# A token-embedding, linear-recurrence and feed-forward tower on one core: products for two values in one GpSimd operation, and a new written order of all stages

## The chip, the cores and the metric

The kernel runs on one core of a Trainium2 chip. A time is the device time of one execution in microseconds (us); the figure for a kernel is the median of its timed runs. Durations inside the kernel are from one profiled execution. PE is TensorE, DVE is VectorE, ACT is ScalarE, POOL is GpSimd, SP is SyncE, which here only issues transfers.

## What is computed

There are 8 sequences of 1024 tokens, and a hidden width of 512. Everything is float32.

```
h = W[x] + A[x] @ B                                   # embedding with a rank-16 addition
y = layernorm(h); delta = y shifted by one token - y
z = tanh((y + delta*mu_x) @ Wx1), in 5 parts of 32; m_i = z_i @ Wx2_i
r, w, k, v, g = five projections of (y + delta*m_i)   # w goes through a rank of 64 and tanh
decay = exp(-exp(w))
for each token, head (32) and key (8) by value (16):
    kv = k * v;  o = r . (S + bonus*kv);  S = S*decay + kv
o = norm of o over the 16 values, times g*sigmoid(g), @ Wo
h = h + o;  h = h + layernorm(h) @ binarised(W).T + bias
```

## The kernel before, in words

The 8192 tokens are cut into 32 blocks of 256 tokens. A block passes through some 160 small stages: its rows are gathered from the table (`gather`, L392), a transposed tail of them is turned on PE (`lora_turn`, L893, matmul L898), the low-rank addition is made (L908, added at L757), the rows are normalised (L500 to L527) and turned (L889), mixed five times (`mix_times_delta` L803 on DVE, `mix_add` L422 on POOL) and projected (L882, L968, L970). The state of the recurrence lies with 128 (head, key) pairs on the partitions in two halves, and 16 values by 256 tokens along the free axis. SP copies each value's row to all partitions that need it (`spread`, L342, two transfers a value, into a ring `vB` of VRING = 6 slots). POOL multiplies it with the keys (`key_value`, L424, operation L432, into a ring `kv` of KVRING = 4 slots). DVE runs the recurrence over it (`scan`, L829, two scans a value), and multiplies two values' states with r in place (`products`, L839). PE sums over the keys (`reduce_heads`, L1031). Then come the sum and norm of o (L858, L647, L447, L449, L1039, L652, L654, L864), the gate (L660, L454), the output projection (`proj_o`, L1047), the second norm, its turn (L889, L668, L777), the feed-forward matmuls (`ffn`, L1060), their scaling (L678), the turn back (`turn_ffn`, L1069), the last addition (L771), and the store (`store`, L684) by a transfer that ACT issues.

Each engine has its own instruction queue and works through it strictly in order. The order is the table `SCHEDULE` (L45): a row is a stage, its part, and a number that says which block it works on. `whole_run` (L143) walks the table once a turn, and in turn s a row handles block s plus its number, if there is such a block. Only the rows of one engine (the prefix: pe, dv, act, gp, sp) stand in an order to one another; between engines only semaphores do. In steady running every engine goes through its part of the table once for each block. On PE the rows' numbers run from -7 to -11, so one turn works on five neighbouring blocks: `pe_agT` on the newest, `pe_fT` on the one four blocks older.

PE writes all but the recurrence's results into four PSUM banks in turn. `fill_places` (L95) gives each fill its bank by its place in the table, and a fill waits until the bank's last content has been taken. So the table also sets which drain each matmul group waits for.

The rows `h` of a block lie in one of four buffers, `q = b.off % 4`. They are gathered, carried along, added to and stored from there. The gather of block b therefore waits for the store of block b-4:

```
wait(pool, stored[q], 16 * (b.off // 4))
for c in range(TC):
    nc.gpsimd.indirect_dma_start(h[:, q, c, :], None, tok, ...).then_inc(rows_in[q], 16)
```

`lora_turn` waits for `rows_in[q]` at PE. The store waits for the last addition `add_ffn` (L771) through the emptied bank of `fT1`.

Of the kernel before, what the change touches and what calls it, by code (L numbers as in the profile page):

```python
# [9 lines left out]
ALU = mybir.AluOpType  # L10
# [3 lines left out]
P = 128  # L14
# [12 lines left out]
TB = 256  # L27
# [3 lines left out]
VRING, KVRING, MXRING = 6, 4, 3  # L31
PAIRS = HV // 2
# [10 lines left out]


SCHEDULE = [  # L45
    ("dv_scan", 15, -25), ("pe_zr", 1, -9), ("act_f", 0, -32), ("gp_kv", 9, -34), ("dv_prod", 6, -25),
    ("sp_spread", 9, -14), ("pe_proj", 0, -9), ("act_c", 0, -30), ("dv_prod", 7, -25), ("gp_add", 1, -33),
    ("dv_ob", 0, -25), ("pe_lora", 0, -8), ("act_d", 0, -30), ("dv_scan", 0, -24), ("sp_spread", 10, -14),
    ("gp_bonus", 0, -34), ("pe_bs", 0, -10), ("dv_ob", 1, -25), ("act_f", 1, -32), ("dv_out", 0, -26), ("gp_kv", 10, -34),
    ("pe_mus", 1, -9), ("act_z", 0, -29), ("dv_zl", 0, -23), ("sp_spread", 11, -14), ("pe_w2", 0, -9), ("dv_out", 1, -26),  # L50
    ("gp_kv", 11, -34), ("act_sq", 0, -31), ("dv_scan", 1, -24), ("pe_wo", 0, -11), ("act_store", 0, -32),
    ("gp_add", 2, -33), ("dv_scan", 2, -24), ("sp_spread", 12, -14), ("pe_mus", 2, -9), ("dv_gate", 0, -24),
    ("act_th", 0, -30), ("gp_kv", 12, -34), ("dv_scan", 3, -24), ("pe_proj", 1, -9), ("dv_scan", 4, -24),
    ("sp_spread", 13, -14), ("act_zr", 0, -29), ("gp_add", 3, -33), ("pe_mus", 3, -9), ("dv_mus", 0, -23),
    ("act_c", 1, -30), ("dv_mus", 1, -23), ("pe_wo", 1, -11), ("gp_kv", 13, -34), ("dv_on", 0, -25), ("sp_spread", 14, -14),
    ("act_rg", 0, -31), ("pe_xT", 0, -8), ("dv_scan", 5, -24), ("gp_kv", 14, -34), ("act_th", 1, -30), ("dv_gate", 1, -24),
    ("pe_xT", 1, -8), ("dv_ruk", 0, -24), ("sp_zg", 0, -13), ("gp_delta", 0, -32), ("act_y", 0, -31), ("pe_red", 0, -10),
    ("dv_agl", 0, -22), ("dv_scan", 6, -24), ("act_agT", 0, -28), ("gp_kv", 15, -34), ("pe_mus", 4, -9),
    ("dv_lora", 0, -22), ("sp_spread", 15, -14), ("act_zr", 1, -29), ("pe_pv", 0, -9), ("dv_lora", 1, -22),
    ("gp_add", 4, -33), ("dv_mus", 2, -23), ("act_c", 2, -30), ("pe_pv", 1, -9), ("dv_zg", 0, -23), ("gp_mix0", 0, -32),  # L60
    ("sp_spread", 0, -13), ("pe_yT", 0, -11), ("act_t2", 0, -29), ("dv_mus", 3, -23), ("gp_kv", 0, -33),
    ("dv_prod", 0, -24), ("pe_yT", 1, -11), ("act_bs", 0, -30), ("dv_scan", 7, -24), ("sp_spread", 1, -13),
    ("pe_red", 1, -10), ("gp_kv", 1, -33), ("act_s1", 0, -28), ("dv_scan", 8, -24), ("dv_mus", 4, -23), ("pe_red", 2, -10),
    ("act_ew", 0, -29), ("gp_kv", 2, -33), ("dv_prod", 1, -24), ("sp_spread", 2, -13), ("pe_ffn", 0, -11),
    ("dv_h2", 0, -25), ("act_n1", 0, -28), ("gp_kv", 3, -33), ("dv_mus", 5, -23), ("pe_ffn", 1, -11), ("act_k", 0, -29),
    ("dv_scan", 9, -24), ("sp_spread", 3, -13), ("gp_sq", 0, -34), ("pe_z", 0, -8), ("dv_mus", 6, -23), ("act_xT", 0, -28),
    ("dv_mus", 7, -23), ("pe_red", 3, -10), ("gp_kv", 4, -33), ("act_xT", 1, -28), ("dv_scan", 10, -24),
    ("sp_spread", 4, -13), ("pe_fT", 0, -11), ("dv_h2", 1, -25), ("gp_gather", 0, -31), ("act_c", 3, -30),
    ("dv_scan", 11, -24), ("pe_fT", 1, -11), ("dv_mus", 8, -23), ("sp_spread", 5, -13), ("gp_kv", 5, -33),
    ("act_s2", 0, -31), ("pe_pg", 0, -9), ("dv_prod", 2, -24), ("act_n2", 0, -31), ("dv_prod", 3, -24), ("gp_kv", 6, -33),  # L70
    ("pe_zr", 0, -8), ("dv_mus", 9, -23), ("sp_spread", 6, -13), ("act_v", 0, -29), ("pe_var", 0, -10), ("gp_add", 0, -32),
    ("dv_scan", 12, -24), ("act_yT", 0, -31), ("dv_prod", 4, -24), ("pe_pg", 1, -9), ("gp_kv", 7, -33),
    ("dv_scan", 13, -24), ("sp_spread", 7, -13), ("act_yT", 1, -31), ("pe_mus", 0, -8), ("dv_prod", 5, -24),
    ("gp_gate", 0, -34), ("dv_yl", 0, -25), ("act_v", 1, -29), ("pe_proj", 4, -9), ("dv_yl", 1, -25), ("sp_spread", 8, -13),
    ("gp_kv", 8, -33), ("act_mx0", 0, -28), ("pe_agT", 0, -7), ("dv_scan", 14, -24),
]


# [73 lines left out]
def tower_kernel(nc, x, tok, b_tok, vecs, wx1, wx2, wr, ww1, ww2, wk, wv, wg, wo, w_ffn, w_ffn_t, out):  # L152
    ctx = ExitStack()
    with ctx:
        def sb(name, shape, dt=F32):
            return ctx.enter_context(nc.sbuf_tensor(name, shape, dt))
# [54 lines left out]
        kT = sb("kT", [P, 2, HH, TB])  # L211
# [4 lines left out]
        vB = sb("vB", [P, VRING, HH, TB])  # L216
        kv = sb("kv", [P, KVRING, HH, TB])
# [104 lines left out]
        @block.sync  # L322
        def _(sp):
            sp.dma_start(idx_i[:, :], x).then_inc(idx_in, 16)
            def rows(w):
                return w.rearrange("(k p) n -> p k n", p=P)

            sp.dma_start(vec_s[:, :], vecs).then_inc(w_vec, 16)
            sp.dma_start(bt_in, b_tok).then_inc(w_b, 16)
            sp.dma_start(wx1_s[:, :, :], rows(wx1)).then_inc(w_x1, 16)  # L330
            sp.dma_start(wx2_in, wx2.rearrange("p (m n) -> p m n", m=5)).then_inc(w_x2, 16)
            sp.dma_start(wv_s[:, :, :], rows(wv)).then_inc(w_v, 16)
            sp.dma_start(wf_t, rows(w_ffn_t)).then_inc(w_f, 16)
# [134 lines left out]
        def _(act):  # L468
# [225 lines left out]
        def _(dve):  # L694
# [118 lines left out]
            def scan(j, v):  # L813
# [303 lines left out]
```

## Time and profile before

| | us |
|---|---|
| timed runs, three | 1766.19, 1772.49, 1786.18; median 1772.49 |
| profiled execution, its own time | 1761.06 |
| its span, first to last instruction | 1759.3 |
| PE busy | 1604.5 (91% of the span) |
| DVE busy | 1517.1 (86%) |
| POOL busy | 1394.2 (79%) |
| ACT busy | 1069.3 (61%) |
| mean granted TensorE clock | 0.975 of full |

The span is 1.8 us shorter than the execution's own time. Busy time counts instructions that overlap once. A matmul's end is modelled, so PE busy says where PE was occupied, not how well. A wait is listed with the engine that waited, what released it, the sum, the count and the longest one. The chain of waits goes back from the last instruction, at each step to what released it.

### The profile page before, as it was taken

How to read it: one execution, taken by the hardware profiler on the slowest of the kernel's cores; microseconds unless marked ns; L12 is line 12 of the kernel's file. 1: busy time of each engine (PE TensorE's matmuls, PEld its weight loads, DVE VectorE, ACT ScalarE, POOL GpSimd, SP SyncE). 2: the span in 40 equal slices, each digit the busy share in tenths (PEclk: the TensorE clock that was granted, in tenths of full speed). 3: DMA queues.
4: the chain of work that ended last, by engine and by line, in shares of the span. 5: the costliest groups of instructions: out<-in, count | busy, mean ns of one | idle time of the engine just before them, and what ended most of it. 6: DMA issues, size and time to landing. Idle time of an engine off the chain costs nothing.

```text
span 1759.3 us, 28164 instructions
## 1 busy us (share of the span) xinstructions
PE 1604.5 (91%) x9504; PEld 1220.0 (69%) x9504; DVE 1517.1 (86%) x2358; ACT 1069.3 (61%) x2121; POOL 1394.2 (79%) x978
## 2 busy tenths in 40 slices
PE   2889999999999999999999999999899999999974
PEld 1667767777777777777777777677777777777752
DVE  4399989899998989899889998899889989899991
ACT  4346765666666666566666666566566656566443
POOL 4588888788888888888878888888878888878750
PEclk9899999999999999999999999999999999999997
DMA  7343445544445554344555444555434455534440
GB/s 254 69 97 73 99 110 125 118 101 87 93 102 125 125 113 101 79 97 111 125 125 110 90 90 97 114 124 125 105 70 93 107 125 125 112 81 93 92 92 24
DMA packets 169453, 184.50 MB, mean 105 GB/s; under 512 B 19424, under 2 KB 154208, under 8 KB 169184
## 3 DMA queue, kind: packets, MB, share of 16 engines
q1 hardware_dynamic: 155488, 144.95, 40.2%
q0 software_dynamic: 5120, 20.98, 4.4%
q10 hardware_dynamic: 8704, 16.78, 2.6%
q8 instruction: 78, 1.28, 0.3%
q14 instruction: 63, 0.52, 0.1%
HBM read 29.53 MB, written 16.78 MB: 26 GB/s over the span
## 4 chain that ended last, share of the span: by engine, by line
PE 55%; DMA 20%; POOL 7%; DVE 6%; issue 5%; ACT 3%; SPq 3%; POOLq 0%; DVEq 0%; ACTq 0%
PE W L882 20%; PE W L1047 12%; DMA h<-in_tok,idx_u 10%; DMA out_h<-h 5%; DMA vB<-vT 4%; PE O L1031 4%; PE W L968 4%; PE W L954 4%; POOL kv L432 3%; PE W L1060 3%; SPq L352 3%; PE W L889 3%; DVE state L829 2%; PE W L1019 2%; PE W L1011 2%
## 5 line engine op out<-in xcount | busy, mean ns | idle before, releaser
L829 DVE TENSOR_TENSOR_SCAN state<-DK,state,kv 128x256 f32<-128x256 f32 x1024 | 697.0, 731 | 19.3 <-POOL kv L432 17.6
L432 POOL TENSOR_TENSOR kv<-vB,kT 128x512 f32<-128x512 f32 x512 | 647.7, 1278 | 50.0 <-DMA vB<-vT 42.5
L422 POOL TENSOR_TENSOR mx<-mx,xT 128x1024 f32<-128x1024 f32 x160 | 349.2, 2183 | 82.1 <-DVE mx L803 82.1
L839 DVE TENSOR_TENSOR state<-state,R 128x1024 f32<-128x1024 f32 x256 | 302.9, 1203 | 0.0
L803 DVE TENSOR_TENSOR mx<-W,delta 128x512 f32<-128x512 f32 x320 | 212.5, 681 | 52.8 <-PE W L954 47.0
L1047 PE MATMUL W<-wo_s,yT 128*128 128x512 f32 x512 | 233.5, 600 | 8.6 <-POOL yT L454 8.0
L882 PE MATMUL W<-mx,wg_s 128*128 128x256 f32 x1024 | 232.5, 380 | 0.0
L882 PE MATMUL W<-mx,wv_s 128*128 128x256 f32 x1024 | 226.2, 379 | 0.0
L882 PEld LDWEIGHTS W<-mx,wg_s 128*128 128x128 f32 x1024 | 192.9, 191 | 26.0 <-issue 0.8
L882 PEld LDWEIGHTS W<-mx,wv_s 128*128 128x128 f32 x1024 | 192.1, 190 | 24.9
L1047 PEld LDWEIGHTS W<-wo_s,yT 128*128 128x128 f32 x512 | 98.6, 198 | 103.8 <-issue 92.9
L954 PE MATMUL W<-zs,wx_s 128*128 128x256 f32 x640 | 134.2, 331 | 2.9 <-ACT zs L486 1.2
L1031 PE MATMUL O<-state,head_sel 128*32 128x256 f32 x2048 | 132.8, 387 | 2.0 <-DVE state L839 2.0
L1060 PE MATMUL W<-y2T_high,wf_s 128*128 128x256 f32 x512 | 129.1, 290 | 1.4 <-DVE y2T_low L777 1.4
L1060 PE MATMUL W<-y2T_low,wf_s 128*128 128x256 f32 x512 | 125.7, 286 | 0.0
L954 PEld LDWEIGHTS W<-zs,wx_s 128*128 128x128 f32 x640 | 94.9, 189 | 38.9 <-issue 31.9
L882 PE MATMUL W<-mx,wk_s 128*128 128x256 f32 x512 | 117.8, 384 | 4.0 <-POOL mx L422 4.0
L417 POOL TENSOR_TENSOR mx<-mx,xT 128x1024 f32<-128x1024 f32 x32 | 70.6, 2207 | 60.2 <-ACT mx L563 60.2
L882 PE MATMUL R<-mx,wr_s 128*128 128x256 f32 x512 | 115.7, 379 | 0.0
L1060 PEld LDWEIGHTS W<-y2T_high,wf_s 128*128 128x128 f32 x512 | 98.0, 191 | 15.2 <-DVE y2T_low L777 14.8
L397 POOL DMA_INDIRECT h<-in_tok,idx_u x64 | 62.4, 976 | 58.0 <-DMA out_h<-h 46.8
L882 PEld LDWEIGHTS W<-mx,wk_s 128*128 128x128 f32 x512 | 96.0, 192 | 16.8 <-POOL mx L422 2.6
(111 smaller groups left out, 2901.3 us busy)
## 6 DMA issues: line engine op xcount, KB each, us to landing
vB<-vT SPq DMA_DIRECT2D x1024, 128.0 KB, 3.3
out_h<-h ACTq DMA_DIRECT2D x32, 512.0 KB, 5.1
zs<-zs SPq DMA_DIRECT2D x32, 64.0 KB, 2.5
state<-in_wx SPq DMA_DIRECT2D x1, 1280.0 KB, 9.1
wv_s<-in_wv SPq DMA_DIRECT2D x1, 1024.0 KB, 17.3
state<-in_w_ffn_t SPq DMA_DIRECT2D x1, 1024.0 KB, 22.1
state<-in_w_ffn SPq DMA_DIRECT2D x1, 1024.0 KB, 25.7
h<-in_tok,idx_u POOLq DMA_INDIRECT x64, 5.9
```

Of the source, the lines that this page charges most:

```text
L417: nc.gpsimd.tensor_tensor(mx[:, 0, :, :], mx[:, 0, :, :], xT[:, n.off % 2, :, 1:TB + 1], ALU.add).then_inc(p_mx0, 1)
L422: nc.gpsimd.tensor_tensor(m, m, xT[:, n.off % 2, :, 1:TB + 1], ALU.add).then_inc(p_add, 1)
L432: nc.gpsimd.tensor_tensor(kv[:, v % KVRING, :, :], vB[:, u % VRING, :, :], kT[:, j.off % 2, :, :], ALU.mult)\
L803: nc.vector.tensor_tensor(mx[:, (1 + a) % MXRING, 2 * i:2 * i + 2, :], w[:, :].rearrange("p (f t) -> p f t", f=2), delta[:, 2 * i:2 * i + ...
L829: ins = nc.vector.tensor_tensor_scan(state[:, v, hh, 1:TB + 1], d_t[:, hh, :], kv[:, v % KVRING, hh, :], state[:, v, hh, 0:1], ALU.mult, A ...
L839: nc.vector.tensor_tensor(s, s, R[:, :].rearrange("p (m a t) -> p m a t", m=1, a=HH).to_broadcast([P, 2, HH, TB]), ALU.mult)\
L882: ins = nc.tensor.matmul(bank, w[:, k, m * P:m * P + cols], src[:, k, :], start=(k == 0), stop=(k == KD - 1))
L954: ins = nc.tensor.matmul(w[:, g * TB:g * TB + TB], wx2_s[:, m, f0:f0 + P], zs[:, m, :], start=True, stop=True)
L968: nc.tensor.matmul(w[0:GLO, 0:TB], ww1_s[:, k, :], src[:, k, :], start=(k == 0), stop=(k == KD - 1), tile_position=(0, 0))
L1031: ins = nc.tensor.matmul(O[m // 2][NH * vi:NH * vi + NH, (m % 2) * TB:(m % 2) * TB + TB], head_sel[:, hh, 0, :], state[:, VG * m + vi, hh, ...
L1047: ins = nc.tensor.matmul(w[:, :], yT[:, m, c:TB:TC], wo_s[:, m, :], start=(m == 0), stop=(m == VT - 1))
L1060: ins = nc.tensor.matmul(w[:, g * TB:g * TB + TB], wf_s[:, k, o * P:o * P + P], y[:, k, :, :].rearrange("p c t -> p (c t)"), start=(k == 0 ...
```

## The change

There are two edits.

First, `key_value` makes the products of two values in one operation of 128x1024 elements instead of two of 128x512; the keys are read twice by a broadcast. Its semaphore `p_kv` now counts pairs (8 a block) instead of values (16), and those that wait for it count accordingly: the scan, the spread, and the copies of k and v.

```
-            def key_value(j, v):
-                if v == 0:
+            def key_value(j, u):
+
+                if u == 0:
                     emptied(pool, j, "pk")
-
-                if v % 2 == 0:
-                    wait(pool, v_scan, j.times(HV, v + 2 - KVRING))
-                u = j.times(HV, v)
-                wait(pool, vb_in[u % VRING], 32 * (u // VRING + 1))
-                nc.gpsimd.tensor_tensor(kv[:, v % KVRING, :, :], vB[:, u % VRING, :, :], kT[:, j.off % 2, :, :], ALU.mult)\
-                    .then_inc(p_kv, 1)
+                wait(pool, v_scan, j.times(HV, 2 * u + 2 - KVRING))
+                slot = j.times(HV, 2 * u) % VRING
+                for v in range(2):
+                    wait(pool, vb_in[slot + v], 32 * (j.times(HV, 2 * u) // VRING + 1))
+                at = 2 * u % KVRING
+                nc.gpsimd.tensor_tensor(kv[:, at:at + 2, :, :], vB[:, slot:slot + 2, :, :],
+                                        kT[:, j.off % 2:j.off % 2 + 1, :, :].to_broadcast([P, 2, HH, TB]), ALU.mult).then_inc(p_kv, 1)
```

```
 def spread(b, v):
-                wait(sp, p_kv, b.times(HV, v + 1 - VRING))
+                wait(sp, p_kv, (b.times(HV, v - VRING) + 2) // 2)
...
 def k_out(n, _):     (and v_out, the same edit)
-                wait(act, p_kv, n.times(HV, -HV))
+                wait(act, p_kv, n.times(PAIRS, -PAIRS))
...
 def scan(j, v):
-                dve.wait_ge(p_kv, j.times(HV, v + 1))
+                dve.wait_ge(p_kv, j.times(PAIRS, v // 2 + 1))
```

A scan of an even value thus waits until both products of its pair are there, and a slot of `vB` comes free with its pair.

Second, `SCHEDULE` is another table: 153 rows instead of 161 (8 fewer `gp_kv`), in another order, with other numbers, so that a turn of PE works on four neighbouring blocks instead of five. Two of its rows:

```
-    ("gp_kv", 8, -33), ("act_mx0", 0, -28), ("pe_agT", 0, -7), ("dv_scan", 14, -24),
+    ("sp_spread", 0, -16), ("pe_zr", 1, -11), ("act_c", 3, -39), ("dv_h2", 1, -35), ("dv_mus", 6, -33), ("pe_proj", 0, -11),
```

On PE, in a turn of the middle of the run, this stands from the turn back of the feed-forward result (L1069) to the turn of the newly gathered rows (L898, which reads `h`). `wg_s` are the weights of g, `R` is the projection r, L938 and L940 spread z, L1039 is the variance. Before:

```order
L1069 MATMUL W<-ident,fT 128x128 x8
L882 MATMUL W<-mx,wg_s 128x256 x8
L938 MATMUL W<-z_high,rank_sel 128x256
L940 MATMUL W<-z_low,rank_sel 128x256
L938 MATMUL W<-z_high,rank_sel 128x256
L940 MATMUL W<-z_low,rank_sel 128x256
L1039 MATMUL W<-yT,head_mean 128x256
L882 MATMUL W<-mx,wg_s 128x256 x8
L954 MATMUL W<-zs,wx_s 128x256 x4
L882 MATMUL R<-mx,wr_s 128x256 x8
L898 MATMUL W<-ident,h 128x128
```

After, the same place begins so:

```order
L1069 MATMUL W<-ident,fT 128x128 x8
L882 MATMUL W<-mx,wx_s 128x256 x4
L882 MATMUL W<-mx,wg_s 128x256 x8
L938 MATMUL W<-z_high,rank_sel 128x256
L940 MATMUL W<-z_low,rank_sel 128x256
L938 MATMUL W<-z_high,rank_sel 128x256
L940 MATMUL W<-z_low,rank_sel 128x256
L1039 MATMUL W<-yT,head_mean 128x256
L882 MATMUL W<-mx,wg_s 128x256 x8
L954 MATMUL W<-zs,wx_s 128x256 x4
L882 MATMUL R<-mx,wr_s 128x256 x8
L938 MATMUL W<-z_high,rank_sel 128x256
```

The projection to z (`wx_s`, L882) now stands in this stretch. L898 no longer follows the projection R: first come the second spread of z (two L938, two L940) and the eight matmuls of L968 and L970, and only then L898.

On POOL, the same run of the queue around the gather (L397 before, L396 after). L447 and L449 add the squares, L454 is the gate's product, L422 (L421 after) is `mix_add`. Before:

```order
L432 TENSOR_TENSOR kv<-vB,kT 128x512 x4
L447 TENSOR_TENSOR yT<-yT 128x512
L449 TENSOR_TENSOR yT<-yT 128x256
L432 TENSOR_TENSOR kv<-vB,kT 128x512
L397 DMA h<-in_tok,idx_u 128x640 x2
L432 TENSOR_TENSOR kv<-vB,kT 128x512 x2
L422 TENSOR_TENSOR mx<-mx,xT 128x1024
```

After:

```order
L432 TENSOR_TENSOR kv<-vB,kT 128x1024 x2
L447 TENSOR_TENSOR yT<-yT 128x512
L449 TENSOR_TENSOR yT<-yT 128x256
L432 TENSOR_TENSOR kv<-vB,kT 128x1024
L396 DMA h<-in_tok,idx_u 128x640 x2
L432 TENSOR_TENSOR kv<-vB,kT 128x1024
L421 TENSOR_TENSOR mx<-mx,xT 128x1024
L454 TENSOR_TENSOR yT<-yT,gate 128x1024
L421 TENSOR_TENSOR mx<-mx,xT 128x1024
```

The gather keeps its place behind the squares and one product. What stands right behind it is now one product of two values and then the first `mix_add` of the next block, directly followed by the gate's product and the second `mix_add`.

## Rows read from the trace of the kernel before

**Rows 1.** The page's busy times by engine, share of the span, instructions.

```profile
PE 1604.5 (91%) x9504; PEld 1220.0 (69%) x9504; DVE 1517.1 (86%) x2358; ACT 1069.3 (61%) x2121; POOL 1394.2 (79%) x978
```

**Rows 2.** Waits of PE, 185 to 1588 us: sum, times, longest.

```profile
PE W L898 <- DMA h<-in_tok,idx_u: 64.2, 28, 4.9
```

**Rows 3.** Stretches: length, busy of PE, PEld, DVE, ACT, POOL, clock, DMA, GB/s.

```profile
185.90:1587.80 1401.90, 1335.63 (x8020) 1020.63 (x8020) 1266.20 (x1972) 895.96 (x1781) 1172.81 (x811) 0.99 0.49 106
963.90:1014.80 50.90, 48.84 (x297) 37.48 (x297) 46.93 (x72) 33.27 (x67) 43.59 (x31) 1.00 0.50 108
1587.80:1759.30 171.50, 133.89 (x765) 96.02 (x765) 123.63 (x183) 82.81 (x161) 96.42 (x66) 0.91 0.33 70
```

**Rows 4.** Chain of waits, 940 to 992 us (start, length); last line: L684's transfer.

```profile
950.75 0.61 DVE h L771
...
951.37 4.99 DMA out_h<-h
...
956.62 0.24 POOL h L397
...
957.94 5.88 DMA h<-in_tok,idx_u
...
963.87 0.33 PE W L898
...
DMA to landing us min/median/max: 3.1/5.1/5.9
```

**Rows 5.** Timeline of PE: start, length, instruction, idle before.

```profile
941.89 0.39 PE L1060 MATMUL W<-y2T_high,wf_s 128*128 128x256 f32 x1
...
945.84 1.89 PE L882 MATMUL W<-mx,wx_s 128*128 128x256 f32 x8
947.65 1.07 PE L1031 MATMUL O<-state,head_sel 128*32 128x256 f32 x16
948.66 1.09 PE L1069 MATMUL W<-ident,fT 128*128 128x128 f32 x8
949.59 3.62 PE L882 MATMUL W<-mx,wg_s 128*128 128x256 f32 x16
...
963.87 0.33 PE L898 MATMUL W<-ident,h 128*128 128x128 f32 x1 [2.14 <-DMA h<-in_tok,idx_u]
963.97 0.36 PE L938 MATMUL W<-z_high,rank_sel 128*128 128x256 f32 x1
...
964.60 0.43 PE L968 MATMUL W<-mx,ww_s 128*64 128x256 f32 x1
...
966.48 0.50 PE L908 MATMUL W<-bt_s,agT_s 64*128 64x512 f32 x2
```

**Rows 6.** Stretches around the longest wait: length, PE busy, clock, DMA, GB/s.

```profile
1270.00:1274.00 4.00, 0.30 (x2) 0.88 0.95 238
1274.00:1278.00 4.00, 2.78 (x13) 0.50 0.65 141
```

**Rows 7.** Groups of POOL: busy us, mean ns of one, idle before.

```profile
L432 POOL TENSOR_TENSOR kv<-vB,kT 128x512 f32<-128x512 f32 x512 | 647.7, 1278 | 50.0 <-DMA vB<-vT 42.5 <-DVE state L829 2.5
L422 POOL TENSOR_TENSOR mx<-mx,xT 128x1024 f32<-128x1024 f32 x160 | 349.2, 2183 | 82.1 <-DVE mx L803 82.1
L440 POOL TENSOR_TENSOR ob<-vT,bsb 128x1024 f32<-128x1024 f32 x32 | 75.7, 2366 | 0.0
```

**Rows 8.** Timeline of DVE, start and length.

```profile
971.61 2.67 DVE L829 TENSOR_TENSOR_SCAN state<-DK,state,kv 128x256 f32<-128x256 f32 x4
974.20 0.66 DVE L803 TENSOR_TENSOR mx<-W,delta 128x512 f32<-128x512 f32 x1
974.78 1.21 DVE L839 TENSOR_TENSOR state<-state,R 128x1024 f32<-128x1024 f32 x1
975.91 0.67 DVE L766 SCALAR_TENSOR_TENSOR h<-h,W 128x512 f32<-128x512 f32 x1
```

**Rows 9.** One line of DVE, duration in ns.

```profile
L789 DVE SCALAR_TENSOR_TENSOR zs<-zs,low_w,t x32: 483/485/1564, 50.4 to 1641.2; 64x256 fp32r<-64x256 f32 x32
```

More of the change, by code:

```diff
@@ L45 @@
 SCHEDULE = [
[L46 to L74, printed above, removed]
-    ("gp_kv", 8, -33), ("act_mx0", 0, -28), ("pe_agT", 0, -7), ("dv_scan", 14, -24),
+    ("dv_scan", 8, -34), ("pe_proj", 4, -12), ("act_c", 2, -39), ("gp_add", 1, -37), ("dv_scan", 9, -34),
@@ new lines @@
+    ("sp_spread", 0, -16), ("pe_zr", 1, -11), ("act_c", 3, -39), ("dv_h2", 1, -35), ("dv_mus", 6, -33), ("pe_proj", 0, -11),
+    ("act_zr", 0, -38), ("gp_kv", 4, -38), ("dv_mus", 7, -33), ("sp_spread", 1, -16), ("pe_agT", 0, -10),
+    ("dv_prod", 3, -34), ("act_rg", 0, -40), ("dv_scan", 10, -34), ("gp_add", 2, -37), ("pe_mus", 1, -11),
+    ("act_th", 1, -39), ("dv_mus", 8, -33), ("sp_spread", 2, -16), ("pe_red", 0, -12), ("dv_scan", 11, -34),
+    ("act_y", 0, -40), ("gp_kv", 5, -38), ("dv_prod", 4, -34), ("pe_lora", 0, -10), ("act_zr", 1, -38), ("dv_mus", 9, -33),
@@ new lines @@
+    ("sp_spread", 3, -16), ("pe_wo", 0, -13), ("dv_scan", 12, -34), ("act_agT", 0, -37), ("gp_kv", 6, -38),
+    ("dv_prod", 5, -34), ("pe_mus", 2, -11), ("dv_scan", 13, -34), ("sp_spread", 4, -16), ("act_t2", 0, -38),
+    ("pe_wo", 1, -13), ("dv_yl", 0, -35), ("gp_add", 3, -37), ("act_s1", 0, -37), ("dv_yl", 1, -35), ("pe_mus", 3, -11),
+    ("dv_scan", 14, -34), ("sp_spread", 5, -16), ("act_n1", 0, -37), ("pe_proj", 1, -11), ("gp_kv", 7, -38),
+    ("dv_scan", 15, -34), ("act_k", 0, -38), ("dv_prod", 6, -34), ("pe_xT", 0, -10), ("dv_prod", 7, -34),
@@ new lines @@
+    ("sp_spread", 6, -16), ("act_xT", 0, -37), ("gp_bonus", 0, -38), ("pe_xT", 1, -10), ("dv_ob", 0, -34),
+    ("dv_ob", 1, -34), ("act_xT", 1, -37), ("pe_bs", 0, -12), ("dv_out", 0, -35), ("sp_spread", 7, -16),
+    ("gp_delta", 0, -36), ("act_s2", 0, -40), ("pe_mus", 4, -11), ("dv_out", 1, -35), ("dv_scan", 0, -33),
+    ("act_bs", 0, -39), ("pe_pv", 0, -11), ("dv_scan", 1, -33), ("gp_add", 4, -37), ("sp_spread", 8, -16),
+    ("pe_pv", 1, -11), ("act_n2", 0, -40), ("dv_zl", 0, -32), ("dv_scan", 2, -33), ("pe_yT", 0, -13), ("act_v", 0, -38),
@@ new lines @@
+    ("gp_mix0", 0, -36), ("dv_scan", 3, -33), ("sp_spread", 9, -16), ("pe_yT", 1, -13), ("act_v", 1, -38),
+    ("dv_gate", 0, -33), ("dv_scan", 4, -33), ("pe_w2", 0, -11), ("gp_kv", 0, -37), ("act_yT", 0, -40), ("dv_scan", 5, -33),
+    ("sp_spread", 10, -16), ("pe_red", 1, -12), ("dv_mus", 0, -32), ("act_yT", 1, -40), ("dv_mus", 1, -32),
+    ("gp_kv", 1, -37), ("pe_ffn", 0, -13), ("act_ew", 0, -38), ("dv_on", 0, -34), ("sp_zg", 0, -15), ("pe_ffn", 1, -13),
+    ("dv_gate", 1, -33), ("act_mx0", 0, -37), ("gp_sq", 0, -38), ("dv_prod", 0, -33), ("pe_red", 2, -12), ("act_f", 0, -40),
@@ new lines @@
+    ("dv_prod", 1, -33), ("sp_spread", 11, -16), ("pe_red", 3, -12), ("dv_ruk", 0, -33), ("gp_kv", 2, -37),
+    ("act_f", 1, -40), ("dv_agl", 0, -31), ("pe_fT", 0, -13), ("dv_mus", 2, -32), ("sp_spread", 12, -16), ("act_c", 0, -38),
+    ("pe_fT", 1, -13), ("dv_zg", 0, -32), ("gp_gather", 0, -35), ("act_c", 1, -38), ("dv_prod", 2, -33), ("pe_z", 0, -10),
+    ("dv_lora", 0, -31), ("sp_spread", 13, -16), ("act_d", 0, -38), ("pe_pg", 0, -11), ("gp_kv", 3, -37),
+    ("dv_mus", 3, -32), ("act_sq", 0, -39), ("dv_lora", 1, -31), ("pe_zr", 0, -10), ("dv_scan", 6, -33),
@@ L76 @@
+    ("sp_spread", 14, -16), ("gp_add", 0, -36), ("act_store", 0, -40), ("pe_var", 0, -12), ("dv_scan", 7, -33),
+    ("dv_h2", 0, -34), ("act_z", 0, -37), ("pe_pg", 1, -11), ("dv_mus", 4, -32), ("sp_spread", 15, -16),
+    ("gp_gate", 0, -38), ("act_th", 0, -38), ("pe_mus", 0, -10), ("dv_mus", 5, -32),
 ]
@@ L623, in v_out @@
                 if i == 0:
-                    wait(act, p_kv, n.times(HV, -HV))
+                    wait(act, p_kv, n.times(PAIRS, -PAIRS))
                     wait(act, p_bv, n.times(1, -1))
```

## The prediction

> **What bounds the kernel now.** I read the busy times first. PE is busy 91% of the span, DVE 86%, POOL 79% [rows 1]: PE is the fullest, with DVE close behind. Next come the waits of PE in the steady part, 185 to 1588 us. There is hardly more than one: L898, the first matmul of a new block, waits for the gathered rows, 64.2 us in 28 times [rows 2]. The stretches give the price of a block. The part from 185.9 to 1587.8 us runs from one L898 to another 27 blocks later, so a block takes 1401.9 / 27 = 51.92 us. A clean block (963.9 to 1014.8, clock 1.00) takes 50.93 us from L898 to L898 (963.87 to 1014.80) [rows 3, 5]. Of that about 2.06 us is the wait at its end (64.2 / 28 is 2.3), so PE's own work is 48.87 us a block.
>
> The difference 51.92 - 48.87 = 3.05 us has two parts: 64.2 / 27 = 2.4 us of waits, and some 0.6 us of slow clock with tiny waits. The clock part at its largest: PE did almost nothing for 4 us (0.30 busy) and then got a granted clock of 0.50, which is the 1.2 GHz level, while its work was there [rows 6]. A wait here costs its length and sometimes a stretch at half speed as well.
>
> The chain of waits says why the rows come late [rows 4, 5]. L1069 starts at 948.66 and is over at about 949.75 (the next matmul starts at 949.59 beside its tail). Then L771 runs at 950.75, the store of block b-4 takes 951.37 to 956.36, POOL issues two gathers from 956.62 and 957.94, and the second lands at 963.82. That is 14.1 us from the end of L1069 to L898. PE has work for only 14.1 - 2.1 = 12.0 us of it in its queue between the two.
>
> **The change, part by part.**
>
> *The place of L898.* Between L1069 and L898 the new order has all that stood there before, 12.0 us, and three groups more: the projection to z, 947.65 - 945.84 = 1.81 us; a spread of z, 964.60 - 963.97 = 0.63 us; and L968 with L970, 966.48 - 964.60 = 1.88 us [rows 5]. Together that is 16.3 us against 14.1 us needed, 2.2 us to spare. The path may itself get longer or shorter: L771 runs twice in a row behind L858 instead of with z_low between, the store is issued at once behind the squares, the gather still has one product ahead of it and one behind. I take it as it is. The store's transfer has been between 3.1 and 5.9 us [rows 4], so even its worst eats only 0.8 us of the 2.2. So the 64.2 us go, and with them what brings the clock down. At 48.87 us a block 27 blocks take 1319.5 us: a gain of 82.4 us.
>
> *What is late next.* PE is the bound then, so a block can't take under 48.87 us, and each other loop has to fit. DVE has 46.93 us busy in a clean block [rows 3]: 1.9 us to spare, 3.1 before. The tightest run that I find is this. In the new order DVE can start the first product with R when the projection R is done, and from there to the feed-forward matmuls (which need y2T_low, L777) its queue holds 6 products with R at 1.13 us, 16 scans in four groups of four at 2.59, 8 mixes at 0.58 to 0.6, 4 additions into h at 0.6 [rows 8], y2T_low twice at 0.6, and L849, L746 and L789 at about 1.9 together: 6.8 + 10.4 + 4.8 + 2.4 + 1.2 + 1.9 = 27.5 us. PE has for the same stretch its block less what lies between the start of L1060 and the end of R. That is 941.89 to the end of R at 961.73 (963.87 less the wait of 2.14) and one more L1031 of 1.0 us, 20.8 us [rows 5]. It leaves 28.1 us, 0.6 us to spare. Other spares that I get in this way, by adding up the queues from one semaphore to the next: the fourth product pair to its scan 0.5 us, ACT's second norm to the turn of y 0.4 us, `mix_add` behind the gather to L968 0.8 us, the gate's DVE product to the next spread of z 0.65 us. None is negative, but five at half a microsecond, each fed by transfers that vary, will not all hold in each block. I charge 0.5 us a block, 13.5 us, and bound it by 0 and by half the gain (1.5 us a block, 40.5 us).
>
> *One operation for two values.* Before, two of 128x512 take 2 x 1278 = 2556 ns. The trace has no 128x1024 product with one operand broadcast and both big, but L440 is close: 128x1024, a broadcast, 2366 ns; L422, an addition without a broadcast, 2183 ns [rows 7]. I take 2366, between 2183 and 2556 (no saving). That is 8 x 0.19 = 1.5 us less POOL work a block, of 43.6 busy in 50.9 [rows 3], so POOL isn't the bound and it is worth nothing by itself. Its cost: the first value of a pair can be scanned only 2366 ns after the start of the operation instead of 1278, 1.09 us later, and both copies must have landed. Queued behind a late product on DVE is the scan and all of the run above. The 0.5 us spare of the fourth pair holds this already. With an operation of 2556 ns it would be 0.3.
>
> The Trainium skill's "GPSIMD Engine Reference", section "Elementwise — side-by-side cycle accounting", names a fixed part for each instruction besides a price for each element, so one merged instruction should save one fixed part. The trace agrees in kind: 2 x 1278 is 190 ns over 2366. By either the sum stays as it is.
>
> *The waits on p_kv.* `spread` of an even value waits for its slot's pair, one product later than before (1.28 us). In the steady part POOL's next use of the slot is three pairs on. The copies of k and v count whole blocks, as before. Both at 0, bounded by 0.3 us a block.
>
> *Fewer blocks in flight.* In full running a block took from L898 to the end of its L1069 four turns less 14.1 us, 189.5 us. In the new order it takes three turns and, between the two on PE, 48.87 - 16.3 = 32.6 us, 179.2. The run's end, 171.5 us from the last L898 [rows 3], is that way with emptier queues and the last store. I credit 6 of the 10 us, between 0 and 10. The start, up to 185.9 us, I leave as it is, give or take 5.
>
> *The sum.* Span 1759.3 - 82.4 + 13.5 - 6 = 1684.4; with the 1.8 us around it 1686.2 for an execution like the profiled one. That one had 1761.06, 11.4 less than the median of the three runs. I add half of it, since the late gathers and slow clocks that may make the others longer are what the change removes: 1692, 4.5% under 1772.5.
>
> **The rivals.**
>
> *A. The spares don't hold.* A loop over DVE, ACT and POOL takes over about half way, near 50.4 us a block. For it: five spares of 0.4 to 0.8 us, DVE at 46.9 of 48.9. Against: the run of DVE above fits by rows. The time: 40.5 instead of 13.5 us, 1719.
>
> *B. The gather's wait stays*, because the change doesn't do what I read: store and gather meet more of the copies of v and their 14.1 us grow by the 2.2. For it: the DMA engines are 49% busy on average [rows 3], but 95% in the stretch before the slow clock [rows 6]. Against: the store's largest is 5.9. A block stays at about 51.9 us, the end gains 6: 1766.
>
> *C. Slower: POOL's queue stands still at the gather.* The gather waits for the store, and behind it stand one pair of products and the `mix_add` that L968 needs, 0.8 to 1.0 us to spare. If the store is late by more than that, each microsecond costs one in each block; from 4.7 us late (1.0 spare, 3.05 gain, and 0.65 for 1%) the kernel is slower by over 1%. At 5.5 us late a block takes 48.9 + 4.5 = 53.4, 27 x 53.4 - 1401.9 = 40 us more, less 6 at the end: 1807. For it: before, four products and a `mix_add` stood there, with POOL idle in between. Against: that store would have to take over 9 us.
>
> *D. By a rule of the skill.* L789 reads two operands of SBUF on DVE. It took 485 ns as a rule and up to 1564 [rows 9], so something held it. A pair operation lasts 1.09 us longer than the single one, so such a hold may last up to 2.4 - 0.5 = 1.9 us. L789 is in DVE's tight run, with 0.6 us to spare: 27 x 1.3 = 35 us, 1727. Against: in the new order POOL stands at that moment before a `mix_add` that waits for DVE, with nothing running. The Trainium skill, "SBUF — State Buffer", section "SBUF: two separate sides", says that a DVE operation with two SBUF inputs and a GpSimd operation exclude each other for a whole instruction. By that rule, the row's 1564 is such a case and the trace agrees.
>
> **How the numbers follow.** The forecast has 0.60, A 0.22, B 0.06, C 0.07, D 0.05. About 1% is what a measurement of this kernel can tell from no change, 17.7 us. Forecast, A and D are faster by more than that: 0.87, less a little for their own tails, 0.86. Within 1% is B and those tails, 0.07. Slower is C, 0.07. The low end is no charge for spares, 10 us at the end, 5 at the start and nothing for the median: 1759.3 - 82.4 - 10 - 5 + 1.8 = 1664. The high end reaches past A and D to 1745 and leaves out B and C.
>
> **What would show it.** Right: no L898 wait for the gathered rows over a few us in sum; clock 1.00 in the steady part; 48.9 to 49.8 us from one L898 to the next; POOL's product at 2.2 to 2.5 us, 256 times; PE's idle time in many small waits on DVE, ACT and POOL. Wrong: a block over 50.4 us. Then the waits of PE say which: L1060 on L777 is DVE's run (with L789 long: D), L968 on the `mix_add` with POOL waiting for the store is C, L898 on the rows is B.

## The result, and the profile after

The changed kernel takes 1662.86 us, the median of 4 runs between 1662.42 and 1664.97; the kernel before took 1769.45 in the same series (4 runs, 1766.19 to 1786.18). The ratio is 0.9382, with a 95% interval of 0.9321 to 0.9443: 6.2% faster. The forecast was 1692 with 1664 as its low end. The way was right, the gain was over a third larger than forecast (106.6 against 77.5 us from 1769.45), and the time lies just below the range.

The busy times by engine, of the kernel after:

```profile
PE 1571.7 (95%) x9504; PEld 1217.5 (73%) x9504; DVE 1500.4 (90%) x2358; ACT 1062.1 (64%) x2121; POOL 1357.1 (82%) x722
```

PE has gone from 91% to 95%, against [rows 1]. The stretches, with the columns of [rows 3]: the steady part from the fifth L898 to the last one, a clean block, and the end:

```profile
189.75:1494.33 1304.58, 1303.45 (x8021) 1015.11 (x8020) 1251.08 (x1972) 889.57 (x1781) 1141.45 (x595) 1.00 0.53 114
962.67:1010.90 48.23, 48.23 (x300) 37.58 (x299) 46.24 (x73) 33.03 (x67) 42.20 (x23) 1.00 0.52 114
1494.33:1660.60 166.27, 129.56 (x747) 94.41 (x745) 120.66 (x184) 81.73 (x158) 91.42 (x45) 0.90 0.35 73
```

In the steady part PE is busy for 1303.45 of 1304.58 us, at full clock (1.00; before 0.99). The part has 27 blocks, as before, so a block takes 48.32 us instead of 51.92. The account of the span is then: start 189.75 - 185.90 = +3.9 us, steady part 1304.6 - 1401.9 = -97.3, end 166.3 - 171.5 = -5.2, together -98.7 (1759.3 to 1660.6).

All waits of PE in that steady part, against [rows 2]:

```profile
PE W L968 <- POOL mx L421: 1.1, 3, 0.4
```

The wait for the gathered rows is gone, and what is left is 1.1 us, on the `mix_add` that stands behind the gather. So two of the prediction's signs of being right came out (no wait for the rows, clock 1.00), and two did not: the block was to take 48.9 to 49.8 us, and PE was to idle in many small waits. The timeline of PE about L898, and the timeline of POOL in the same block:

```profile
1005.00 3.62 PE L882 MATMUL R<-mx,wr_s 128*128 128x256 f32 x16
1008.27 0.47 PE L938 MATMUL W<-z_high,rank_sel 128*128 128x256 f32 x1
...
1009.02 0.43 PE L968 MATMUL W<-mx,ww_s 128*64 128x256 f32 x1
...
1010.90 0.33 PE L898 MATMUL W<-ident,h 128*128 128x128 f32 x1
```

```profile
999.28 2.37 POOL L432 TENSOR_TENSOR kv<-vB,kT 128x1024 f32<-128x1024 f32 x1
1001.79 0.99 POOL L396 DMA_INDIRECT h<-in_tok,idx_u  x1
1003.09 0.94 POOL L396 DMA_INDIRECT h<-in_tok,idx_u  x1 [0.30 <-DMA vB<-vT]
1004.05 2.37 POOL L432 TENSOR_TENSOR kv<-vB,kT 128x1024 f32<-128x1024 f32 x1
1006.40 2.18 POOL L421 TENSOR_TENSOR mx<-mx,xT 128x1024 f32<-128x1024 f32 x1
```

The second gather is issued at 1003.09 and lands at 1009.13 (6.0 us, which is also the median of all 64), and L898 starts at 1010.90: 1.8 us to spare. That is more than most blocks have. From the fifth block on the rows land 0.7 to 2.1 us ahead of L898, 1.5 us at the median. The `mix_add` ends at 1008.58, 0.44 us ahead of L968. The pair operation and the two lines of the rivals, groups and single lines:

```profile
L432 POOL TENSOR_TENSOR kv<-vB,kT 128x1024 f32<-128x1024 f32 x256 | 604.9, 2370 | 23.8 <-DMA vB<-vT 16.5
```

```profile
L789 DVE SCALAR_TENSOR_TENSOR zs<-zs,low_w,t x32: 483/485/486, 49.8 to 1544.2; 64x256 fp32r<-64x256 f32 x32
...
DMA to landing us min/median/max: 3.1/5.0/5.7
```

A pair takes 2370 ns against [rows 7]. L789 never takes over 486 ns, against up to 1564 in [rows 9]. The last line is the store's: 5.0 us, at most 5.7.

### The profile page after: what moved, and what is told of

Read it like the earlier page. It is cut to its first block, busy times and chain, and to the rows that moved or that the text cites. A ratio compares the mean times of both kernels' runs of the same rounds, so it can differ in the third digit from the quotient of the medians.

```text
span 1660.6 us, 27940 instructions
## 1 busy us (share of the span) xinstructions
PE 1571.7 (95%) x9504; PEld 1217.5 (73%) x9504; DVE 1500.4 (90%) x2358; ACT 1062.1 (64%) x2121; POOL 1357.1 (82%) x722
## 4 chain that ended last, share of the span: by engine, by line
PE 85%; ACT 4%; POOL 4%; DMA 2%; issue 2%; SPq 2%; DVE 1%; POOLq 0%; DVEq 0%; ACTq 0%
PE W L882 33%; PE W L1047 14%; PE W L1060 7%; PE O L1031 7%; PE R L882 6%; PE W L954 4%; PE W L968 4%; PE W L889 3%; SPq L351 2%; PE W L1069 2%; POOL kv L432 2%; PE W L1019 1%; PE W L1011 1%; DMA vB<-vT 1%; PE W L908 1%
## 5 line engine op out<-in xcount | busy, mean ns | idle before, releaser
L829 DVE TENSOR_TENSOR_SCAN state<-DK,state,kv 128x256 f32<-128x256 f32 x1024 | 688.7, 729 | 20.9 <-POOL kv L432 19.8
L432 POOL TENSOR_TENSOR kv<-vB,kT 128x1024 f32<-128x1024 f32 x256 | 604.9, 2370 | 23.8 <-DMA vB<-vT 16.5
L421 POOL TENSOR_TENSOR mx<-mx,xT 128x1024 f32<-128x1024 f32 x160 | 349.6, 2186 | 153.5 <-DVE mx L803 153.2
L1047 PE MATMUL W<-wo_s,yT 128*128 128x512 f32 x512 | 235.5, 604 | 8.0 <-POOL yT L454 8.0
L882 PE MATMUL W<-mx,wg_s 128*128 128x256 f32 x1024 | 231.9, 380 | 0.0
L882 PE MATMUL W<-mx,wv_s 128*128 128x256 f32 x1024 | 226.3, 379 | 0.1
L882 PEld LDWEIGHTS W<-mx,wg_s 128*128 128x128 f32 x1024 | 195.1, 191 | 26.7
L882 PEld LDWEIGHTS W<-mx,wv_s 128*128 128x128 f32 x1024 | 192.2, 190 | 25.1 <-issue 0.3
L1047 PEld LDWEIGHTS W<-wo_s,yT 128*128 128x128 f32 x512 | 96.2, 197 | 108.5 <-issue 99.8
L954 PE MATMUL W<-zs,wx_s 128*128 128x256 f32 x640 | 142.1, 344 | 7.8 <-DVE mx L803 7.1
L954 PEld LDWEIGHTS W<-zs,wx_s 128*128 128x128 f32 x640 | 98.3, 194 | 41.3 <-issue 28.7
L882 PE MATMUL W<-mx,wk_s 128*128 128x256 f32 x512 | 120.2, 389 | 0.0
L882 PE MATMUL R<-mx,wr_s 128*128 128x256 f32 x512 | 115.7, 379 | 0.0
L503 ACT ACTIVATE nmean<-total 128x2 f32<-128x2 f32 x64 | 13.3, 208 | 149.9 <-DVE h L757 126.5
L882 PEld LDWEIGHTS W<-mx,wk_s 128*128 128x128 f32 x512 | 98.0, 196 | 13.1 <-issue 0.3
L660 ACT ACTIVATE yT<-ob,gn_half 128x256 f32<-128x256 f32 x128 | 66.5, 590 | 59.5 <-DVE ob L864 59.5
```

Source lines behind the costliest of these rows:

```text
L432: nc.gpsimd.tensor_tensor(kv[:, at:at + 2, :, :], vB[:, slot:slot + 2, :, :], kT[:, j.off % 2:j.off % 2 + 1, :, :].to_broadcast([P, 2, HH, ...
L660: ins = nc.scalar.activation(yT[:, m, :], ob[:, t.off % 2, m, :], ACT.Identity, bias=gn_half[:, VT + m:VT + m + 1], scale=gn_half[:, m:m + 1])
L882: ins = nc.tensor.matmul(bank, w[:, k, m * P:m * P + cols], src[:, k, :], start=(k == 0), stop=(k == KD - 1))
L954: ins = nc.tensor.matmul(w[:, g * TB:g * TB + TB], wx2_s[:, m, f0:f0 + P], zs[:, m, :], start=True, stop=True)
L1047: ins = nc.tensor.matmul(w[:, :], yT[:, m, c:TB:TC], wo_s[:, m, :], start=(m == 0), stop=(m == VT - 1))
```

## The experiments

A block here is the mean over the 27 blocks from the fifth L898 to the last one. Ratios are to the kernel before, run on the same chip in the same series; its median was between 1769 and 1783 us there. The kernel after was not run again in these series, so differences in us between a run and after are between series, and the block times of the profiled executions are the closer comparison. e5, e6 and e7 have two timed runs each, the others four or more. An edit moves the lines: L898 appears as L897 to L901, and L968 as L970 or L971.

| run | time us | ratio, 95% interval | block us |
|---|---|---|---|
| before (profiled) | 1761 | | 51.92 |
| after | 1662.9 | 0.938, 0.932 to 0.944 | 48.32 |
| e1 new order, single products | 1673.4 | 0.942, 0.935 to 0.948 | 48.69 |
| e10 new order, L898 forward | 1699.5 | 0.954, 0.950 to 0.959 | 49.47 |
| e5 new order, gather 2.4 us later | 1685.3 | 0.951, 0.942 to 0.959 | 49.08 |
| e6 new order, gather 4.6 us later | 1822.2 | 1.028, 1.019 to 1.037 | 53.95 |
| e7 new order, more DVE work | 1670.5 | 0.942, 0.934 to 0.950 | 48.50 |
| e3 old order, five buffers | 1705.8 | 0.961, 0.954 to 0.968 | 49.94 |
| e8 e3, gather earlier | 1769.1 | 0.996, 0.993 to 1.000 | 52.30 |
| e4 old order, L898 later | 1800.6 | 1.014, 1.006 to 1.022 | 52.97 |
| e2 old order, pairs, second place | 1908.4 | 1.073, 1.065 to 1.081 | 56.99 |
| e9 old order, pairs, first place | 1848.2 | 1.041, 1.036 to 1.046 | 55.12 |
| e11 e2 with five buffers | 1806.0 | 1.014, 1.010 to 1.019 | 53.27 |

**e1, the pair operation undone in the new order.** Each pair row of the table becomes two rows at the same place, and the old `key_value` with its old counts is back.

```
-("gp_kv", 4, -38)
+("gp_kv", 8, -38), ("gp_kv", 9, -38)
```

> The new order with the old product, two operations of 128x512 in the place of each pair. Theory P (the place of L898 in PE's order gives the gain, the pair operation next to nothing): POOL gets 0.15 to 0.2 us more per pair, 1.2 to 1.5 us a block, with 1.1 to 4.0 us idle before its mix_add; the time stays at 1663 to 1670 us and a block at 48.2 to 48.5. Theory Q (the pair operation matters, since POOL's queue has room only with it): at least a quarter of the 106 us goes, over 1690 us, with PE waiting for the mix_add or for y2T_low.

It took 1673.4 us, 0.37 us a block and 10.5 us in all more than after. Theory Q falls: the new order gives nine tenths of the gain by itself. Theory P's "next to nothing" (to 1670 us, a block to 48.5) was a little low. The waits of PE from 200 to 1400 us show where POOL's 1.5 us more went:

```profile
PE W L971 <- POOL mx L425: 9.0, 24, 0.6
```

L971 is L968, and it waits for the `mix_add` behind the gather in nearly each block; in the kernel after it does so three times in all.

**e10, L898 moved back to its old neighbour in the new order.**

```
-("pe_proj", 4, -12), ("pe_zr", 1, -11), ("pe_proj", 0, -11), ("pe_agT", 0, -10)
+("pe_proj", 4, -12), ("pe_agT", 0, -10), ("pe_zr", 1, -11), ("pe_proj", 0, -11)
```

> The changed kernel with L898 moved forward to its old neighbour, directly behind the projection R, ahead of the spread of z and of L968/L970 (2.6 us of PE's work); the rest of the new order stays. In the trace of after the rows land at about 1009.1 and R is over at 1008.3. Theory P (this place is what the gain over the wait rests on): L898 waits 0.8 us a block and 0.3 us of tail with it, a block takes 49.3 to 49.6 us, 1690 to 1702 us. Rival (the place is worth nothing, the rows come early enough by the rest of the order): within 5 us of 1663.

It took 1699.5 us and 49.47 us a block, both as theory P had it. The wait is back, 0.8 us a block (19.8 us in 24 waits, PE, 200 to 1400 us):

```profile
PE W L900 <- DMA h<-in_tok,idx_u: 19.8, 24, 1.8
```

L898 now starts 2.6 us of PE's work sooner. With the median spare of 1.5 us that foretells 1.1 us a block, and 49.47 - 48.32 = 1.15 is what a block lost: the listed 0.8 and 0.3 us of tail (more on the tail below). Theory P had the 0.8 from the clean block's larger spare.

This place alone is worth 36.7 us of the 106.6 (by the ratios to before, 0.954 and 0.938, some 29 us). The new order also puts the projection to z, 1.8 us of PE's work, ahead of L898, and that was not undone. If its place counts in the same way, without it the wait would be 0.8 + 1.8 = 2.6 us and the block 51.3 us, against 51.92 before. This is an estimate from e10's numbers and wasn't run.

**e5 and e6, the gather later on POOL in the new order.**

```
 e5: ("gp_kv", 2), ("gp_kv", 3), ("gp_gather", 0), ("gp_add", 0)
 e6: ("gp_kv", 2), ("gp_kv", 3), ("gp_add", 0), ("gp_gather", 0)
```

> The changed kernel with the gather moved behind the pair product that follows it, 2.37 us later. In its trace the rows land at about 1009.1 and L898 starts at 1010.9, so 1.8 us are to spare. Theory P (the spare before L898 is the change's main part, and a wait costs its length and a hidden tail of 0.3 us): the wait of L898 is 0.6 us a block, a block goes from 48.3 to 49.1 or 49.2, the time to 1685 to 1695 us. Rival (the gather's distance isn't what counts, some other loop does): within 5 us of 1663.

> The changed kernel with the gather moved behind that pair product and the mix_add that L968 needs, 4.6 us later. Theory P: the wait of L898 is 2.8 us or more a block and a block takes 51.3 or more, partly at half clock; over 1750 us, so that the move alone takes back the gain. Rival: under 1700.

e5 came out at 49.08 us a block and 1685.3 us, the numbers of theory P, but not by its mechanism. PE, 200 to 1400 us:

```profile
PE W L970 <- POOL mx L423: 15.4, 16, 2.4
PE W L900 <- DMA h<-in_tok,idx_u: 0.9, 1, 0.9
```

The rows were hardly ever late. The product that now stands ahead of the gather ran into copies of v that had not landed (POOL waited for them 27.1 us in 32 cases; in the kernel after it was 5.2 us in 12 cases, over its longer steady part), and held up the `mix_add` behind it. e5 is thus no evidence on the gather's spare; it shows that the gather also fills a gap in which the copies land. e6 is evidence. PE's wait, and the steady part with its clock (0.95) third from the end:

```profile
PE W L900 <- DMA h<-in_tok,idx_u: 75.2, 22, 3.6
```

```profile
193.48:1650.24 1456.76, 1364.71 (x8019) 1040.12 (x8020) 1260.51 (x1972) 885.52 (x1781) 1144.16 (x594) 0.95 0.48 102
```

The wait is 3.4 us a block, and the granted clock falls to a mean of 0.95, full speed with stretches at half. One of these, just after a wait (it ended at 1001.9), in the columns of [rows 3]:

```profile
1004.00:1008.00 4.00, 4.00 (x17) 1.66 (x10) 3.61 (x8) 0.13 (x1) 0.77 (x1) 0.50 0.47 89
```

Of the 5.6 us a block more, 3.4 is the listed wait and some 0.3 its tail. That leaves 1.9 us. The missing clock, 5% of 54 us or 2.7 us, is enough for them, since part of it falls into the waits. One row of the table moved by two places takes back the whole gain and 2.8% more (interval 1.9 to 3.7%).

**e7, more work on DVE in the new order.** A sum over 128x512 elements ahead of L777, whose result nobody uses.

```
+                if i == 0:
+                    nc.vector.tensor_reduce(spare[:, :], wo_s[:, 0, :], AX.X, ALU.add)
                 dve.wait_ge(a_yh, t.times(2, i + 1))
```

> The changed kernel with one more operation on DVE in each block, a sum over 128x512 elements just ahead of y2T_low (L777), about 0.6 us. DVE has 2.0 us idle in a block of 48.23, but y2T_low ends 0.3 us before the feed-forward matmuls need it. Theory S (the spares of the new order are as thin as summed, and all of them held): 0.3 to 0.6 us more a block, 1672 to 1682 us. Rival (DVE has slack there, the charge of 0.5 us a block was wrong in kind): within 3 us of 1663.

The operation takes 656 ns, the block became 0.18 us longer, the time 1670.5 us. That is less than either number of theory S and more than the rival's. From one start to the next the operation holds DVE for 0.58 us, so 0.4 us of it were hidden: a thin spare, near the 0.6 that the prediction had summed.

**e3 and e8, the wait's cause taken away in the old order.** Five buffers for the rows instead of four; to have room for the fifth, the gate is computed with the value weights and the gate weights are not loaded. e8 also moves the gather.

```
-        h = sb("h", [P, 4, TC, ROW])
+        h = sb("h", [P, 5, TC, ROW])
...
-        wg_s = sb("wg_s", [P, KD, D])
+        wg_s = wv_s
 e8: ("gp_mix0", 0), ("gp_gather", 0), ("gp_kv", 0), ("gp_kv", 1)
```

> The old order and the old product with five buffers for the rows instead of four, so that a gather waits for a store that was over a block before. To make room the gate is computed with the value weights and the gate weights are not loaded (a result other than the reference's, the same number of matmuls). Theory P: POOL's 1.8 us wait at the gather goes, the rows land 1.8 us earlier and L898 waits 0.3 us instead of 2.1. Of the clean block's 50.93 us some 48.9 to 49.3 are left, and the clock stays at 1.00: 1675 to 1700 us. Theory H (a listed wait hides a tail of 0.34 us more, the modelled end of the last matmul before it): with no wait at all the old order takes 48.53 a block, with a rest of 0.3 the block is 48.8 to 49.2. Theory R (the old order as a whole is the cause, its other loops are at 51 to 52 us too): under 20 us gained, over 1750.

> The old order and old product with five buffers for the rows (again the value weights in the place of the gate weights), and the gather moved forward behind the mix of z, some 10 us earlier, so that L898 can't wait for it. Theory H: the old order then takes 48.5 to 48.8 us a block, 1660 to 1672 us, so its PE work was never over 48.6 and the order's other loops fit. Rival R (the old order has other loops behind this one): 49.3 or more a block, over 1685 us, with waits of PE on DVE or POOL.

e3 gains 3.9%, some two thirds of the change's gain by the ratios and 2.0 of the 3.6 us a block, without a new order and without pairs. (Its start is also 3.6 us shorter than before, 182.27 to the fifth L898, perhaps for the weights that are not loaded.) Theory R falls, and theory P is 6 us short: L898 still waits, though less (PE, 182 to 1530 us).

```profile
PE W L897 <- DMA h<-in_tok,idx_u: 20.5, 23, 1.6
```

e8 was to take away that rest, and lost all of it. L898 waits no more, but PE does in another place (200 to 1400 us):

```profile
PE W L1039 <- POOL yT L451: 50.7, 23, 3.8
```

The gather's two issues take POOL 2.3 us, and ahead of the first products and the squares they make the squares (L451 here) late by 2.2 us a block for the variance on PE. Theory H's time for e8 was wrong; rival R was right. So the old order had a second limit right behind the first. The other half of theory H, that PE's work in the old order was never over 48.6 us a block, holds, as a block of e3 shows below.

**e4, the place of L898 alone, in the old order.** L898 goes behind the spread of z and L968/L970, L908 behind the next L954, and the stages of DVE and ACT that take their results follow.

```
-("pe_zr", 1), ("pe_proj", 0), ("pe_lora", 0), ("pe_bs", 0), ("pe_mus", 1) ... ("pe_agT", 0)
+("pe_zr", 1), ("pe_proj", 0), ("pe_agT", 0), ("pe_bs", 0), ("pe_mus", 1), ("pe_lora", 0)
```

> The old order with L898 moved behind the spread of z and L968/L970, as the new order has it, the low-rank matmul L908 behind the next L954, and the stages of ACT and DVE that take L898's result moved back by as much. Five blocks in flight as before, one value per product. Theory P: PE has 2.5 us more work before L898 than before, and the wait of 2.1 to 2.4 goes nearly whole: a block at 48.6 to 49.2 us, 1675 to 1695 us. Theory R (the whole new order is needed, or fewer blocks in flight): over 1730 us. Theory H: the block without a wait is 48.53, against 48.87 by my own sum.

A miss for theory P: 1800.6 us, 1.4% slower than before (interval 0.6 to 2.2%). The wait for the rows is gone and three others have come (PE, 200 to 1400 us):

```profile
PE W L1050 <- DVE mx L806: 39.2, 23, 1.8
PE W L941 <- DVE gate L813: 20.2, 22, 1.1
PE W L971 <- POOL mx L425: 7.2, 16, 0.6
```

L1050 is the output projection. It reads nothing of L806's result; what it waits for is its PSUM bank, since the four banks are dealt out by the table's order and moving two stages with their three fills gave it a bank that a late mix on DVE empties. L941 waits in the same way for the gate's product. The edit was more than the place of L898, so e4 says nothing on what that place is worth in the old order, and the time in theory R's range doesn't bear out theory R. In the new order e10 does say it: there only three neighbouring fills trade banks.

**e2, e9 and e11, the pair operation in the old order.** e2 has each pair at the place of its second value, e9 at that of its first, e11 is e2 with the five buffers of e3 (and the value weights for the gate).

```
 e2: ("gp_kv", 4), ("gp_kv", 5)  ->  the pair at the place of 5, behind the gather
 e9: the same pair at the place of 4, ahead of the gather
```

> The old order with the pair operation, each at the place of the pair's second value. Theory P: the wait of L898 for the gathered rows stays at 2.1 to 2.5 us a block, a block takes 51.5 to 52.3, the time is 1760 to 1780 us. Theory Q: a quarter of the gain or more comes with the pair alone, under 1743 us.

> The old order with the pair operation, now each at the place of the pair's first value, so that the product of values 4 and 5 stands ahead of the gather. In the run with the second value's place the scan waited up to 5.3 us for a pair that stood behind the gather. Theory L (that loop, scan to store to gather to product, was the whole loss): 1760 to 1785 us, a block at 51.5 to 52.5, as before. Rival (a pair needs both copies and its first value is ready 1.1 us later, so the old order loses with any place): 53 us a block or more, over 1800.

> The old order with the pair operation at the place of the second value, which took 57.0 us a block, now with five buffers for the rows (value weights in the place of the gate weights), so that POOL doesn't stand at the gather until the store is over. Theory L (the loss is one loop: pair behind the gather, scan behind the pair, last addition and store behind the scan, gather behind the store): it opens, and a block takes 50 to 52.5 us, 1705 to 1780. Rival (the pair's later first value and its second copy are the loss, loop or not): 54 us or more, over 1820.

All three are slower than before, by 7.3, 4.1 and 1.4% (e2, e9, e11). Neither P nor Q foresaw e2. What waits in it, POOL's wait for the store and DVE's for the pair (200 to 1400 us):

```profile
POOL h L398 <- DMA out_h<-h: 79.7, 21, 4.3
```

```profile
DVE state L831 <- POOL kv L434: 183.5, 63, 6.3
```

POOL stands at the gather 3.8 us a block for the store; the pair that the scan needs stands behind the gather; the last addition and the store stand behind the scan. That is a loop. PE's own wait stands at L898 again (89.0 us in 21 cases), now for its bank, which the last step of the norm of o on DVE empties late. e11 opens the loop with the fifth buffer, and a block takes 53.3 us, outside theory L's 50 to 52.5 and outside the rival's 54 or more. The fifth buffer gives 2.0 us a block without pairs too (e3), so like is to be compared with like: the pairs cost 57.0 - 51.9 = 5.1 us a block with four buffers and 53.3 - 49.9 = 3.3 with five. The loop is some 1.7 us of the cost, and the larger part is there without it; DVE still waits for pairs (115.0 us in 67 cases). In e9 theory L fails as well, and the rival's numbers come out (over 53 us a block, over 1800): POOL waits for copies (58.1 us in 44 cases) and the rows are late again for PE (68.6 us in 21). A pair needs a second copy and gives its first value 1.1 us later, and it also moves the stages behind it on POOL. Which share each of these has wasn't tried.

## Why the prediction was right and wrong

*What bounds the kernel.* Right. Taking away the cause of L898's wait gives 3.9% (e3), and bringing the wait back costs 36.7 us (e10) or everything (e6).

*The place of L898.* Right in kind, and somewhat large in size: 2.2 us to spare were worked out, 1.8 us are there in the clean block and 1.5 at the median, and e10 puts back the wait that follows from them. In the clean block the path from L1069 to the landing is 14.0 us (L1069 over at 995.16, rows at 1009.13), as long as before. What is shorter than worked out is PE's work between the two, 15.7 us (995.16 to 1010.90) instead of 16.3, and 0.34 of that is the error of the next paragraph, which is also in the 12.0.

*A block at 48.87 us of PE's own work.* This step failed, and with it the low end of the range, which charged nothing for spares but still took 48.87 as the floor. The clean block is 48.23, and over 27 blocks this is 17 us. The step took the block less its listed wait. But a listed wait starts at the modelled end of the last matmul, and matmuls overlap. Before, the timeline reads:

```profile
1009.13 3.62 PE L882 MATMUL R<-mx,wr_s 128*128 128x256 f32 x16
1014.80 0.33 PE L898 MATMUL W<-ident,h 128*128 128x128 f32 x1 [2.06 <-DMA h<-in_tok,idx_u]
```

From the start of the projection R to the next matmul are 5.67 us; after, where nothing is waited for, the same 16 matmuls take 1008.27 - 1005.00 = 3.27. So the wait cost 2.40 us, not the listed 2.06: 0.34 us of tail was counted as PE's work. Two runs bear this out. In e10 the blocks whose only wait is that of L898 take 48.5 us (a few 48.7) without it, whether it lasted 0.2 us or 1.8, and the shortest block of after takes 48.22: some 0.3 us are added that don't grow with the wait. And e3 has a block of the old order in which PE waits for nothing, in the columns of [rows 3]:

```profile
834.81:883.36 48.55, 48.55 (x297) 37.54 (x297) 46.04 (x73) 32.18 (x64) 42.84 (x30) 1.00 0.50 111
```

It takes 48.55 us, where 50.93 - 2.40 is 48.53. The other 0.30 us, down to 48.23, lie in differences between neighbours in the queue (in the clean block, from a group's start to the next one's, L1047 takes 6.55 us before and 6.18 after, L954 3.49 and 3.72, L1019 0.78 and 0.68); that they come from the order was not tried.

*The charge of 0.5 us a block for thin spares.* Failed too: it is 48.32 - 48.23 = 0.09 us, 2.4 us instead of 13.5. The spares were real and thin (e7: 0.4 us hidden; e1: 1.5 us of POOL work shows up as 0.37), but all held. That transfers vary was true (the rows' spare went from 0.7 to 2.1 us); that something would come late for it in each block was assumed, and no row stood behind it. Charge and floor together are 28.4 us, and the forecast was 29.1 too high. That the two are so near is in part luck: the addition for the median was 5.3 us too high as well, and the start and the end together 4.7 us too low. In passing, the prediction gives DVE's spare in the clean block before as 3.1 us; by its rows it is 50.93 - 46.93 = 4.0. No term uses it.

*One operation for two values.* The size was right, 2370 ns for 2366. "Worth nothing by itself" was wrong both ways: 0.37 us a block in the new order (e1), and in the old order a loss of 77 to 129 us (e9, e2), of which I had only the small later first value.

*Fewer blocks in flight.* The end gave 5.2 us for 6. The start cost 3.9 of the 5 allowed for.

*The addition for the median.* Half of 11.4 us was added; after, the median lies 0.4 us over the profiled execution. Before, four runs spread over 20 us, after over 2.6. That waits made the spread isn't shown: e10 waits in each block, and its four runs lie within 1.9 us, at a clock of 1.00 in the steady part.

*The rivals.* A fell: the spares held. B fell: the store's landing stayed at 5.0 us. C did not happen, POOL waited at the gather for the store 1.5 us in all of the steady part; but its mechanism is real: in the old order e2 shows it, a queue that stands at the gather with a product behind it that the scan needs. D fell: L789 has 483 to 486 ns in every block, and no POOL operation runs beside it in any. Before, it took over 486 ns in 13 of 32 blocks, each time beside an L432, and each time it ended 0.28 to 0.29 us after that product. The scans (L829), whose decay operand lies in PSUM, kept to 715 to 753 ns, though 891 of the 1024 ran beside a POOL operation. The Trainium skill, "SBUF — State Buffer", section "SBUF: two separate sides", by which a DVE operation with two SBUF inputs and a GpSimd operation exclude each other, fits the 1564 ns of before and the 486 of after; no run here varied that alone.

## What to carry to other kernels

When one transfer on a cross-engine loop ends last at a saturated engine, count the work that this engine has queued between the two ends of the loop, and compare it with the path's length from the trace: 15.7 against 14.0 us here in a clean block, and 12.0 before, where the path was 14.1. Then check every other loop in the same way before moving anything, since in an order written out by hand one or two rows moved (e6, e8, e4) can cost more than the wait that it removes, through a bank or a queue that has nothing to do with it. And to see what an engine's own work is, take the spacing of starts with nothing waited for, not a block less its listed wait.

## What was unexpected about the hardware

A wait of PE costs more than the profile lists, by an overlapped tail of some 0.3 us (0.34 by the starts in before), here with float32 matmuls of 256 columns. Waits of 3.4 us in each block came with a mean granted clock of 0.95 (e6), waits of 0.8 us with 1.00 (e10). The DVE operation L789 was stretched from 485 ns to as much as 1564 by POOL products beside it, and shows this as a longer duration and not as a wait. And GpSimd's two gather issues, 2.3 us of its queue, were enough in another place to undo a gain of 63 us (e8).
